# Second attention: where the query preparation and the output bias are computed

### What does this kernel compute?

```python
def _fq_sym(x, axis):
    s = jnp.max(jnp.abs(x), axis=axis, keepdims=True) / 127.0
    s = jnp.maximum(s, 1e-08)
    q = jnp.clip(jnp.round(x / s), -127.0, 127.0) * s
    return x + jax.lax.stop_gradient(q - x)
...
q = (x @ Wq + bq).reshape(1, B * N, H, hd)              # H = 16 heads, hd = 32
kv = (cond @ Wkv + bkv).reshape(1, -1, 2, H, hd)        # 2888 keys
...
q = jnp.transpose(q * scale, (0, 2, 1, 3))
q = _fq_sym(q, axis=-1)
k = _fq_sym(k, axis=-1)
v = _fq_sym(v, axis=2)
attn = jnp.einsum('bhqd,bhkd->bhqk', q, k)
attn = jax.nn.softmax(attn.astype(jnp.float32), axis=-1)
attn = _fq_unsigned(attn, axis=-1)
out = jnp.einsum('bhqk,bhkd->bhqd', attn, v)
out = jnp.transpose(out, (0, 2, 1, 3)).reshape(B, N, C)
return out @ Wp + bp
...
x = x + jnp.tanh(g_xattn[1]) * _L1_xattn_ref(_layernorm(x, axis=-1), ctx_2048, ...)
```

### What does the change do?

VectorE before added the bias to the queries out of PSUM in three parts, took the maxima by part, scaled and rounded. Now ScalarE copies the three parts out of PSUM, GpSimd adds the bias and later multiplies by the inverse steps (all 512 columns at once), and VectorE takes one maximum over all heads, the steps and the rounding. The operations for the steps are written as `scalar_tensor_tensor` with tiles of constants. The output bias is multiplied by the gate once, GpSimd adds it to the tile's tokens ahead of time, and VectorE then adds the gated projection in one operation for each part in place of two. The slots of the next tile's steps move. The last tile's 16 heads are turned in one piece rather than two. The helper that the old `steps_q` calls:

```diff
--- before.py
+++ after.py
@@ -992,6 +992,7 @@
         wq, wp = sb("wq", [128, KC, D]), sb("wp", [128, KC, D])
         bq_sb, bp_sb = sb("bq", [128, D]), sb("bp", [128, D])
+        ones, tiny = sb("ones", [128, H1]), sb("tiny", [128, H1])
         xn, xnT = sb("xn", [128, D]), sb("xnT", [128, KC, 128])
         qb = sb("qb", [128, D])
         amax, qinv = sb("amax", [128, H1]), sb("qinv", [128, H1])
@@ -1009,7 +1010,7 @@
         E = sb("E", [128, 2, KEYS1], I16)
         I = sb("I", [128, 2, 128 * NK], BF16)
         IT = sb("IT", [128, NIT, NK, 128], BF16)
-        On, OT, y = sb("On", [128, D]), sb("OT", [128, KC, 128]), sb("y", [128, D])
+        On, OT = sb("On", [128, D]), sb("OT", [128, KC, 128])
         zero = sb("zero", [128, D])
@@ -1021,7 +1022,9 @@
         w_in, bias_in, pack_in = sem("w_in"), sem("bias_in"), sem("pack_in")
         zero_ready, wp_ready = sem("zero_s"), sem("wp_ready")
         xn_ready, xnT_ready, q3_ready, q_ready = sem("xn_s"), sem("xnT_s"), sem("q3_s"), sem("q_s")
-        qnew_ready = sem("qnew_s")
+        qb_ready, q_scaled, qnew_ready = sem("qb_s"), sem("q_scaled"), sem("qnew_s")
+        xb_ready = sem("xb_s")
         m_full = [sem(f"m{s}_full") for s in range(PARTS)]
         m_done = [sem(f"m{s}_done") for s in range(PARTS)]
         e_full = [sem(f"e{s}_full") for s in range(PARTS)]
@@ -1042,8 +1045,10 @@
             t, i, packed = spot(u)
             if packed:
                 return {3: ("o", t - 1), 4: ("y0", t - 1), 5: ("y1", t - 1), 6: ("y2", t - 1)}.get(i)
-            before = {3: "o", 5: "y0", 6: "y1", 7: "y2"}
-            after = {2: "x", 8: "q0", 9: "q1", 10: "q2", 12: "q3a", 13 if t + 1 == LAST else 15: "q3b"}
+            before = {3: "o", 6: "y0", 7: "y1", 8: "y2"}
+            after = {0: "x", 2: "q0", 4: "q1", 5: "q2", 12: "q3a"}
+            if t + 1 < LAST:
+                after[15] = "q3b"
             if t and i in before:
                 return before[i], t - 1
             return (after[i], t + 1) if i in after else None
@@ -1119,7 +1124,8 @@
                 take((("q3a", "q3b")[j], t))
                 pe.wait_ge(q3_ready, t + 1)
                 out = pX[:].bitcast(BF16)
-                for h in range(8):
+                for h in range(8 if t < LAST else H1):
                     mm = nc.tensor.transpose(out[0:96, h * r:(h + 1) * r],
                                              q3[0:r, 8 * j + h, :, :].rearrange("p a d -> p (a d)"), identb[0:r, 0:r])
                 mm.then_inc(x_full, 1)
@@ -1150,7 +1156,7 @@
             def scores_max(u, s):
                 t, i, packed = spot(u)
                 if s == 0 and i % 8 == 0:
-                    pe.wait_ge(q_ready, 2 * t + (2 if packed else i // 8 + 1))
+                    pe.wait_ge(q_ready, 2 * t + i // 8 + 1)
                 if u > (1, 1, 0)[s]:
                     pe.wait_ge(e_done[(1, 2, 0)[s]], u - (1, 1, 0)[s])
@@ -1236,7 +1242,30 @@
             for i in range(2):
                 mm = nc.gpsimd.memset(I[:, i, KEYS1:128 * NK], 0.0)
             mm.then_inc(pad_ready, 1)
+            def add_bias_q(t):
+                r = rows(t)
+                pool.wait_ge(qb_ready, t + 1)
+                nc.gpsimd.tensor_tensor(qb[0:r, :], qb[0:r, :], bq_sb[0:r, :], ALU.add).then_inc(q_scaled, 1)
+            def scale_q(t):
+                r = rows(t)
+                heads = lambda t_: t_[0:r, :].rearrange("p (h d) -> p h d", d=D1)
+                pool.wait_ge(qnew_ready, t + 1)
+                nc.gpsimd.tensor_tensor(heads(qb), heads(qb), qinv[0:r, :].unsqueeze(2).to_broadcast([r, H1, D1]), ALU.mult)\
+                    .then_inc(q_scaled, 1)
+            def add_bias_O(t):
+                r = rows(t)
+                nc.gpsimd.tensor_tensor(X[0:r, t, :], X[0:r, t, :], bp_sb[0:r, :], ALU.add).then_inc(xb_ready, 1)
+            pool.wait_ge(bias_in, 32)
+            add_bias_q(0)
+            scale_q(0)
             for u in range(NU):
+                t, i, packed = spot(u)
                 for s in range(PARTS):
                     key, keys = PIECE[s]
                     if s == 0 and u >= 2:
@@ -1244,16 +1273,30 @@
                         pool.wait_ge(it_in[(u - 2) % NIT], 32 * ((u - 2) // NIT + 1))
                     pool.wait_ge(e_done[s], u + 1)
                     nc.gpsimd.tensor_copy(I[:, u % 2, key:key + keys], E[:, u % 2, key:key + keys]).then_inc(rounded, 1)
+                    if s == 0 and i == 1 and t:
+                        add_bias_O(t - 1)
+                    if s == 0 and i == 6 and not packed:
+                        add_bias_q(t + 1)
+                    if s == 0 and i == 9 and not packed:
+                        scale_q(t + 1)
+            add_bias_O(LAST)
         @block.scalar
         def _(act):
             def copy_extra(use):
-                if use is None or use[0] not in ("x", "o", "q3a", "q3b"):
+                if use is None or use[0] in ("y0", "y1", "y2"):
                     return
                 name, t = use
                 r = rows(t)
                 act.wait_ge(x_full, PLACE[use] + 1)
-                if name == "x":
+                if name in ("q0", "q1", "q2"):
+                    a, b = COLS[int(name[1])]
+                    nc.scalar.copy(qb[0:r, a:b], pX[0:r, 0:b - a]).then_inc(x_free, 1)
+                    if name == "q2":
+                        act.drain()
+                        act.sem_inc(qb_ready, 1)
+                elif name == "x":
                     nc.scalar.copy(xnT[:, :, 0:r], pX[:, 0:KC * r].rearrange("p (c t) -> p c t", c=KC)).then_inc(x_free, 1)
                     act.drain()
                     act.sem_inc(xnT_ready, 1)
@@ -1263,9 +1306,9 @@
                     act.drain()
                     act.sem_inc(OT_ready, 1)
                 else:
-                    j = 0 if name == "q3a" else 1
-                    nc.scalar.copy((Q3T if r == 128 else Q3P)[:, 8 * j:8 * j + 8, :],
-                                   pX[:].bitcast(BF16)[0:96, 0:8 * r].rearrange("p (r t) -> p r t", t=r)).then_inc(x_free, 1)
+                    j, n = (0 if name == "q3a" else 1), (8 if t < LAST else H1)
+                    nc.scalar.copy((Q3T if t < LAST else Q3P)[:, 8 * j:8 * j + n, :],
+                                   pX[:].bitcast(BF16)[0:96, 0:n * r].rearrange("p (r t) -> p r t", t=r)).then_inc(x_free, 1)
                     act.drain()
                     act.sem_inc(q_ready, 1)
@@ -1284,7 +1327,7 @@
                                      scale=qpack[:, i:i + 1] if packed else qstep[:, t % 2, i:i + 1],
                                      accum_out=den[:, t % 2, i, s:s + 1]).then_inc(e_done[s], 1)
-            for name in ("x", "q3a", "q3b"):
+            for name in ("x", "q0", "q1", "q2", "q3a", "q3b"):
                 copy_extra((name, 0))
             for u in range(NU + LAG):
                 for s in range(PARTS):
@@ -1303,28 +1346,27 @@
                 nc.vector.tensor_scalar(xn[0:r, :], X[0:r, t, :], mv[0:r, t, 0:1], rstd[0:r, t, :], ALU.subtract, ALU.mult)\
                     .then_inc(xn_ready, 1)
-            def take_q(t, part):
+            def maxima_q(t):
                 r = rows(t)
-                a, b = COLS[part]
-                dve.wait_ge(x_full, PLACE[(f"q{part}", t)] + 1)
-                nc.vector.tensor_tensor(qb[0:r, a:b], pX[0:r, 0:b - a], bq_sb[0:r, a:b], ALU.add).then_inc(x_free, 1)
-                dve.drain()
-                a, b = HEADS[part]
-                nc.vector.tensor_reduce(amax[0:r, a:b], heads(qb, r)[:, a:b, :], AX, ALU.max, apply_absolute_value=True)
+                dve.wait_ge(q_scaled, 2 * t + 1)
+                nc.vector.tensor_reduce(amax[0:r, :], heads(qb, r), AX, ALU.max, apply_absolute_value=True)
             def steps_q(t):
                 r = rows(t)
-                step = qstep[0:r, t % 2, :]
-                dve.drain()
-                fake_quant_steps(nc, dve, amax[0:r, :], step, qinv[0:r, :], SCALE)
-                nc.vector.tensor_scalar(nqstep[0:r, t % 2, :], step, -1.0, None, ALU.mult)
-                dve.drain()
-                dve.sem_inc(qnew_ready, 1)
-            def quantise_q(t):
+                step, inv, more = qstep[0:r, t % 2, :], qinv[0:r, :], ones[0:r, :]
+                dve.drain()
+                nc.vector.scalar_tensor_tensor(step, amax[0:r, :], SCALE / 127.0, tiny[0:r, :], ALU.mult, ALU.max)
+                dve.drain()
+                nc.vector.reciprocal(inv, step)
+                nc.vector.scalar_tensor_tensor(nqstep[0:r, t % 2, :], step, -1.0, more, ALU.mult, ALU.mult)
+                dve.drain()
+                nc.vector.scalar_tensor_tensor(inv, inv, SCALE, more, ALU.mult, ALU.mult).then_inc(qnew_ready, 1)
+            def round_q(t):
                 r = rows(t)
-                nc.vector.tensor_tensor(heads(qb, r), heads(qb, r), qinv[0:r, :].unsqueeze(2).to_broadcast([r, H1, D1]), ALU.mult)
-                dve.drain()
+                dve.wait_ge(q_scaled, 2 * t + 2)
```

(37 more changed lines are left out.)

### What did one profiled run look like?

How to read it: one execution, slowest core, us unless ns; L and a number is a source line. 1 busy time by engine, 2 the same in 40 slices (tenths; PEclk the granted TensorE clock), 3 DMA queues, 4 the chain that set the end, 5 groups by cost and what they waited for, 6 DMA issues and landing times. The chain is left out here.

```text
span 1878.5 us, 26198 instructions
## 1 busy us (share of the span) xinstructions
PE 1615.0 (86%) x9011; PEld 912.6 (49%) x9011; DVE 1110.0 (59%) x2176; ACT 846.7 (45%) x1521; POOL 345.4 (18%) x374
## 2 busy tenths in 40 slices
PE   5899999999999998588999458888888888699993
PEld 1555555555555554475555224444343443547772
DVE  4564645455464544544777858888888888231112
ACT  1433443434343434440444328868778787212210
POOL 0000000000000000000000016656556566020013
PEclk9899999999999999799999759989899999789997
DMA  9100000000000000500110069989899899688974
GB/s 298 41 1 20 0 20 0 20 0 20 0 20 4 16 5 0 218 1 23 34 34 26 1 229 173 162 144 160 144 162 151 147 164 151 152 275 288 337 246 131
DMA packets 350957, 188.74 MB, mean 100 GB/s; under 512 B 306242, under 2 KB 312302, under 8 KB 350862
## 3 DMA queue, kind: packets, MB, share of 16 engines
q1 hardware_dynamic: 346574, 173.60, 39.7%
q0 software_dynamic: 4288, 13.90, 2.1%
HBM read 90.86 MB, written 21.23 MB: 60 GB/s over the span
## 5 line engine op out<-in xcount | busy, mean ns | idle before, releaser
L1140 PE MATMUL d_pS<-K3T,d_Q3T 96*128 96x512 bf16 (+1 forms) x1152 | 320.7, 390 | 73.1 <-DVE d_mx L1334 54.2
L1283 ACT ACTIVATE d_E<-d_pS,d_nm,d_qstep 128x1024 int16<-128x1024 f32 (+1 forms) x288 | 331.4, 1151 | 97.7 <-PE d_pS L1140 84.2
L1334 DVE TENSOR_REDUCE d_mx<-d_pS 128x1 f32<-128x1024 f32 (+1 forms) x300 | 340.5, 1155 | 36.9 <-PE d_pS L1140 30.6
L1246 POOL CAST d_I<-d_E 128x1024 bf16<-128x1024 int16 (+1 forms) x300 | 297.1, 999 | 220.1 <-ACT d_E L1283 173.8
L1140 PEld LDWEIGHTS d_pS<-K3T,d_Q3T 96*128 96x128 bf16 x1152 | 85.2, 100 | 233.6 <-DVE d_mx L1334 141.7
L351 ACT ACTIVATE a_P<-a_pS,a_nm,a_qscale 100x461 f32<-100x461 f32 x128 | 94.2, 736 | 229.4 <-DVE a_nm L458 229.3
L831 POOL MEMSET identb<- 128x128 bf16 x1 | 0.2, 204 | 855.9 <-POOLq L546 855.9
L456 DVE TENSOR_REDUCE a_mx<-a_pS 100x1 f32<-100x461 f32 x128 | 81.2, 634 | 102.8 <-PE a_pS L255 99.4
L223 PE MATMUL a_pR<-a_wq,a_xnT 128*100 128x512 f32 x256 | 121.4, 619 | 6.7 <-DVE a_qr L409 5.9
L254 PE MATMUL a_pS<-a_kT,a_qT 128*100 128x461 f32 x256 | 120.7, 553 | 4.6 <-ACT a_kT L347 2.6
L283 PE MATMUL a_pY<-a_wo,a_aT 128*100 128x512 f32 x256 | 115.8, 595 | 5.3 <-DVE a_aT L477 5.3
(11 more groups left out here) (298 smaller groups left out, 2441.3 us busy)
## 6 DMA issues: line engine op xcount, KB each, us to landing
e_w<-in_w SPq DMA_DIRECT2D x28, 704.0 KB, 7.3
e_w<-in_w SPq DMA_DIRECT2D x28, 512.0 KB, 8.4
xslot<-d_zero SPq DMA_DIRECT2D x28, 256.0 KB, 7.9
e_got<-xslot SPq DMA_DIRECT2D x28, 256.0 KB, 4.7
yslot<-e_y POOLq DMA_DIRECT2D x28, 256.0 KB, 6.9
a_kr<-in_ctxT SPq DMA_DIRECT2D x8, 722.0 KB, 4.0
scratch<-in_ctxF SPq DMA_DIRECT2D x11, 512.0 KB, 3.8
e_w<-in_w SPq DMA_DIRECT2D x28, 192.0 KB, 9.6
```

What stands on the lines that cost most here:

```text
L1140: mm = nc.tensor.matmul(out[:, a:a + n], Q3T[:, i, :], K3T[:, i, key + a:key + a + n], start=True, stop=True)
L1246: nc.gpsimd.tensor_copy(I[:, u % 2, key:key + keys], E[:, u % 2, key:key + keys]).then_inc(rounded, 1)
L1283: nc.scalar.activation(E[:, u % 2, key:key + keys], pE[s][:, 0:keys], ACT.Exp, bias=nm[:, u % 2:u % 2 + 1], scale=qpack[:, i:i + 1] if pac ...
L1334: nc.vector.tensor_reduce(mx[:, first + s:first + s + 1], pM[s][:, 0:PIECE[s][1]], AX, ALU.max)\
```

### What were the times without the change?

| quantity | value |
|---|---|
| median of three runs | 1884.08 us (1876.55 to 1889.83) |
| the profiled execution's own time | 1880.28 us |
| its span in the profile | 1878.5 us |
| busy share of the span: PE, DVE, ACT, POOL | 86%, 59%, 45%, 18% |
| units of the second attention in the profile | from 1112 us to about 1600 us |

### What was expected?

VectorE was taken to lead the second attention's units, with DMA transposes as ceiling. Savings of 4.5 us a tile, 27 for six tiles, less 2 for the first tile's preparation and 3 for DMA waits, gave 22: 1862 us, range 1843 to 1879.

### Did it help?

New time over old: 0.996, so close to no change.

| | before | after |
|---|---|---|
| median of 20 runs | 1881.46 us (1873.64 to 1892.46) | 1874.39 us (1860.47 to 1882.92) |
| ratio, with its 95% interval | | 0.996 (0.9943 to 0.9977) |
| span of the profiled execution | 1878.5 us | 1872.8 us |

The change makes the kernel faster by 7 us, where 22 were forecast. The interval of the ratio, on a base of 1880 us, is 4 to 11 us.

A forecast was written before the change was run, and what follows sets the result against it.

The forecast's parts named there:

- two slow step operations: VectorE's query steps in the second attention: 0.764 + 0.667 us against 0.175 for an operation of 16 columns, saving 1.08 a tile.
- The clock, taken as a reserve: Second attention: shorter stalls should let TensorE keep its clock, granted at 0.93 and 1.00 in two stretches; outside the sum.
- The rest of the sum: VectorE savings a tile: query bias 0.96 us, inverse-step multiplication 0.71, output bias 0.96, gaps of about eight operations 0.1 each.
- allowance for DMA waits: Second attention: 3 us of the sum lost to DMA waits as the pace falls towards the transposes' ceiling.
- add to the unit nearly whole: Second attention: VectorE works in order between the scores' maxima, so its steps for neighbouring tiles lengthen units nearly fully.
- the forecast's terms (0.96 + 0.96 us a tile, six tiles): Bias additions taken from VectorE in the second attention: 0.96 us a tile for the queries, 0.96 for the output.
- What was feared: GpSimd's additions delay casts and transposes, and VectorE stalls: 5 us a tile, 30 against 27, giving 1889 us; slower 0.07.
- the ceiling of the transposes: Second attention: DMA engines already 0.91 to 0.94 busy, so no more than some 38 us of the 464 can go.
- the 2 us set down for it: First tile's preparation, with nothing to hide behind, grows by an estimated 2 us from work given to ScalarE and GpSimd.

### Why was the prediction wrong?

The forecast was 1862 us, 22 us faster; the kernel became 7 us faster (ratio 0.996, 0.9943 to 0.9977). The direction was right, the size three times too large.

**The main cause.** Three of the four operations that compute the query steps still end only with a GpSimd cast when they meet one. In their new place they hold up VectorE, and TensorE behind it, in one unit of every tile but the first, and each time TensorE's granted clock falls within 2 us of the stall's end; in the first tile, which has no such stall, it doesn't fall there. With the steps in another form (reciprocal on VectorE, three small operations on ScalarE, no floor of 1e-8) and all else as changed, the kernel took 1853.0 us, ratio 0.9857 (0.9827 to 0.9887); with the steps left out for all tiles but the first, 1853.6 us, ratio 0.9861. So these four operations cost the changed kernel about 19 us; with the other form it runs 27 us below the kernel before. That it is mainly the wait, and not four more operations in the unit, the traces tell: in the tile in which no cast ran beside them they made their unit 0.7 us longer than it is without them, and in the five tiles in which one to three of them waited, 1.5 to 2.5 us.

**The step that failed: two slow step operations were expected to fall to 0.175 us each, 1.08 us a tile.** The forecast gave no reason why the new form should be spared what made the old one slow. The trace of the kernel before shows what that was:

```profile
1403.89 1.04 POOL L1246 CAST d_I<-d_E 128x1024 bf16<-128x1024 int16 x1 [0.77 <-ACT d_E L1283]
1403.90 1.06 DVE L748 TENSOR_SCALAR d_qstep<-d_amax 128x16 f32<-128x16 f32 x1
...
1405.29 1.04 POOL L1246 CAST d_I<-d_E 128x1024 bf16<-128x1024 int16 x1 [0.36 <-ACT d_E L1283]
1405.36 1.00 DVE L753 TENSOR_SCALAR d_qinv<-d_qinv 128x16 f32<-128x16 f32 x1
1406.44 0.17 DVE L1320 TENSOR_SCALAR d_nqstep<-d_qstep 128x16 f32<-128x16 f32 x1
...
1408.01 0.61 PE L1140 MATMUL d_pS<-K3T,d_Q3T 96*128 96x512 bf16 x1 [3.66 <-DVE d_mx L1334]
```

The two slow operations each end with a cast (1404.93 and 1406.33); the neighbour of the same shape is short because no cast runs beside it. In the first tile, with no cast beside them, the slow ones took 0.17 us as well. In the changed kernel the operations took 0.18, 0.11 and 0.18 us ahead of the first unit, when GpSimd had no cast to make, and 0.83, 0.74 and 0.81 in a later tile, with the last ending at 1308.51 us where the last of three casts ended at 1308.48. On the mean the three operations still took 1.21 us a tile, against 1.61 before: a gain of 0.4 us, not 1.08. That is 4 us over six tiles; the larger part of the 19 us lies in the length of the waits, in TensorE's idle time and in the units behind it, for which the forecast had no term.

The Trainium skill, "SBUF — State Buffer", section "Who interferes with whom", says that a VectorE instruction with two SBUF inputs contends with a GpSimd instruction that reads SBUF, that `tensor_scalar` can contend in a two-port mode, in which the one that issues first gets the shared ports for its whole length, and that an instruction with at most one SBUF input outside these modes doesn't contend. The new form takes its constants from a tile, which gives it two SBUF inputs. The traces agree: the new form took 0.74 to 0.97 us beside a cast against 0.11 to 0.18 without, the old one up to 1.06 against 0.17, and the reciprocal 0.25 us in both cases.

**The clock, taken as a reserve, was a loss.** The forecast let shorter stalls give TensorE its clock back. The steps' stall did become shorter: in their unit TensorE idled 2.0 to 3.7 us before, in six tiles, and 1.2 to 2.2 us after, in five. But the granted clock of the stage went from 0.94 to 0.92, and of the 96 units' time 76 us lay at the low level, 1.2 GHz, where it had been 51. So the length of this stall alone doesn't set the clock, and why shorter stalls went with a lower clock stays open. With the steps left out the clock is 0.97, with 31 us at the low level, and of the 24 us that the 96 units then lose only 10 are in the stalled unit itself; 12 are in the five units behind it. One of these took 6.3 us in the four tiles in which 3 to 4 us of it lay at 1.2 GHz, and 5.0 in the same tiles without the steps. That the lower clock causes those 12 is read from the traces; no run changed the clock alone. The 20 runs of the changed kernel fit it: the fastest, 1860.5 us, had a mean clock of 0.945 over the whole execution and the slowest, 1882.9 us, 0.932. By a straight line through the 20 a hundredth of the clock goes with 12 us, so the medians of 0.935 with the steps and 0.944 without them would stand for about 10 us, an estimate.

**The rest of the sum came out about right in size, and that is in part luck.** Without steps, the kernel before took 1874.8 us, ratio 0.9967 (0.9946 to 0.9989), and the changed one 0.9861: between these two the rest of the change is worth 20 us, and the forecast without its 6.5 us for the steps comes to 27 - 6.5 - 2 = 18.5 before its allowance for DMA waits. The account of the four kernels is then: 20 us gained by the rest; the steps make 6 us in the kernel before (1 - 0.9967) and 19 us in the changed one (0.996 - 0.9861), 13 us more; 7 us remain. But the 6 us are not the price of the steps' own stall. Leaving them out of the kernel before made their unit 13 us shorter over six tiles; right behind it the rounding, 0.96 us until then, now began inside a cast and took 1.63 us in five of the six tiles, TensorE idled up to 3.0 us behind it, and the two units there became 10 us longer. So the 20 us hold the removal of this second stall, and a clock of 0.97 against 0.95, neither of which is in the forecast's sum.

**That VectorE's work would "add to the unit nearly whole" held only in some units.** In units in which TensorE also projects for a neighbour tile an added VectorE operation of 0.68 us was absorbed by VectorE's wait for scores (0.88 us, 0.29 left) and the units kept their 5.1, 4.6 and 4.7 us; in a unit without a projection the same operation made 3.9 us into 4.5. Eighteen such operations cost 3 us in the first place and 7 in the second, with overlapping intervals. In the unit with the steps it held: a chain of steps of 1.6 us made that unit 1.5 us longer, one of 2.7 us 2.5. With both bias additions put back on VectorE the kernel took 1879.3 us, ratio 0.9987 (0.9964 to 1.0011): about 5 us above the change (1 to 10 by the interval), where the forecast's terms (0.96 + 0.96 us a tile, six tiles) give 11.5. How the 20 us divide among the bias additions, the scaling and the new slots, once no steps stall, was not measured.

**What was feared did not come.** GpSimd's added operations (1.26, 1.26 and 1.05 us a tile) did not starve the transposes: the form with ScalarE's steps keeps them all and runs the stage at a DMA share of 0.92, against 0.91 before the change, 27 us below the kernel before. So the ceiling of the transposes did not hold the changed kernel either, at a share of 0.87. Nor did the first tile's preparation grow by the 2 us set down for it: from the stage's first VectorE operation to its first bias operation it took 30.5 us, against 30.9 before.

### What carries over to other kernels?

When a small operation takes several times as long as a neighbour of the same shape, look in the timeline for what it ends with. A new place or another instruction may keep the wait: here both forms on VectorE waited for GpSimd's casts, while the reciprocal and the same work on ScalarE did not. When work is to be moved off an engine, look first for the stall that will be left: here one of 1.2 to 2.2 us of TensorE's time in five tiles went with 19 us, and hid what the other moves were worth. Leaving an operation out tells its price only if nothing else runs into a new wait in its place. Price a removed operation by the unit it lies in: where another engine ends that unit, the operation was free and its removal is worth little, as with the 0.68 us that a wait of 0.88 us took in.

### What was not expected of the hardware?

A VectorE operation of 16 columns can take as long as a GpSimd cast of 1024 (0.97 us against 1.04), while a reciprocal of the same 16 columns takes 0.25 us beside the same cast. And stalls of TensorE of 1.2 to 2.2 us, once in five tiles of some 78 us each, went with a granted clock of 0.92 over the whole stage; without them it was 0.97. Stalls of up to 3.7 us in the kernel before went with 0.94.
